# Transfers for the inverse sums, biases on GpSimd and mask logits of rank 64 in a two-layer AdaLN kernel

## The chip, the cores and the metric

The kernel runs on the 8 cores of one Trainium2 chip. Each core does two of the sixteen batch rows, and the cores don't talk to each other. The metric is the device time of one execution in microseconds (us), that of the slowest core. Times are medians of several executions; the profile is of one more execution.

## The reference, cut to what matters

All is float32. `x` has 16 rows of 256 tokens with 128 features. Two layers follow, each of two sublayers, and each sublayer is `x = x + gate * f(layernorm(x) * (1 + c) + s)`, where gate, c and s come from a conditioning vector of the row.

```python
# layer 0, first sublayer (SCAN): gated recurrence over the tokens, then an output product with a bias
g = sigmoid(x @ Wg + bg);  h_t = (1 - g_t) * h_(t-1) + g_t * x_t;  out = h @ Wout.T + bout
# layer 0, second sublayer (CHOOSE): feed-forward in which a mask picks 1 of 64 in each of 8 groups
lr = xf @ m1                                   # 128 -> 64
mask_logits = lr @ m2 + mb                     # 64 -> 512 = 8 groups of 64
pick = argmax over each group;  mid = relu(xf @ w1 at the picks);  res = mid @ (w2 at the picks) + b2
# layer 1, first sublayer (ATTEND): causal attention, 16 heads of 64, rotary q and k
probs = softmax(causal(q @ k.T / 8));  out = (probs @ v) @ wo.T
# layer 1, second sublayer (GELU): low-rank feed-forward
out = gelu(x @ U1 @ V1 + b1) @ U2 @ V2 + b2
```

## The kernel before

Each engine has one instruction stream, written out by hand, and semaphores order the streams. The order of the calls in each stream is thus the order of work, and a stream stops at a wait until it is met. A core's two rows (row 0 and row 1) are staggered: while one is in a sublayer's products, the other is normalised. A row's 256 tokens are two tiles of 128.

**Normalising.** VectorE finds mean and variance, GpSimd takes the power -1/2 (`find_rstd`), VectorE normalises to `xn`, TensorE transposes (`to_d_major`), and VectorE or ScalarE scales and shifts to `hT` (`modulate`). After the products VectorE multiplies by the gate (`apply_gate`) and adds to x (`add_step`).

**Front (up to 46 us).** Loads are issued by SyncE, ScalarE and GpSimd. TensorE runs a few filler products (`keep_warm`), the modulation and gate products, then per row `find_z` (gate of the recurrence), `scan_bias` and `scan_out`, then `mask_bias` and `find_logits`, `turn_hits`, `find_hidden`, `find_first`, `feed_bias` and `feed_out`. A bias is put into PSUM by a product of a matrix with a row of ones and a matrix whose first row is the bias (lines 867, 878, 908, 997). The mask weights m1 and m2 are first multiplied to one 128x512 matrix (line 937, copied out by ScalarE at 721), so that the logits are one product of the 128 features.

**Attention (46 to 116 us).** A unit u is a pair of heads of one row; there are 16. The loop over u in TensorE's stream (line 1134) does `turn(u)`, `project(u + 4)`, `scores(u + 2)`, `weigh(u)`, `fill_slot(u)` (a slice of the values v) and `project_out(u - 1)`. `turn` transposes the exponentials (6 transposes) and, after a wait for VectorE, the inverse sums spread to 64 columns a head (2 transposes at line 1061). ScalarE copies both to `turned` (line 752). `weigh` multiplies with the values, and VectorE scales the result by the inverse sums from `turned` (`scale_heads`, line 493), from which `project_out` adds into one bank. VectorE also swaps and multiplies for the rotary embedding, finds the row maxima and inverts the sums (`invert`, line 481: a reciprocal and a shuffle that spreads it); GpSimd multiplies by sine and adds (lines 620 and 629); ScalarE takes the exponentials. Buffers go round: three score banks, two turn banks, four places for probs and turned, two for inv and oT.

**Tail.** The transposes, normalising and modulation of GELU row 0 are done within the last units (`to_d_major(GELU, 0)` after unit 12). After the last output product come `down_bias`, `up` and `down` of row 0 and of row 1, and the output stores on SyncE.

## Time and profile before

| | us |
|---|---|
| median of 3 timed runs | 128.64 (128.59 to 128.97) |
| the profiled execution's own time | 129.64 |
| its span on the slowest core (0) | 127.8 |
| spans of the other cores | 125.0 to 126.7 |
| TensorE busy | 118.2 (93%) |
| VectorE busy | 87.1 (68%) |
| ScalarE busy | 70.1 (55%) |
| GpSimd busy | 60.3 (47%) |

Busy time counts overlapping instructions of an engine once; TensorE's includes each product's way through the array, so a busy TensorE isn't one at its peak. The time of an execution is the span and 1.84 us around it. In the rows further down, L and a number is a line of the kernel, PEld is TensorE's load of weights, `<-` names what an instruction reads or waited for, and SPq, ACTq and POOLq are the issues of transfers.

### The profile page before, as it was taken

To read this page: it belongs to the slowest core of one execution; us is meant where nothing else is said; L and a number is where in the kernel's file an instruction comes from. 1 tells how busy PE (TensorE), PEld (TensorE's weight loads), DVE (VectorE), ACT (ScalarE), POOL (GpSimd) and SP (SyncE) were. 2 spreads that over 40 slices of the span, in tenths; PEclk is the share of its full clock that TensorE was granted. 3 is DMA by queue.
4 is the path that set the end of the run, shared out by engine and by line. 5 is a ranking of instruction groups with operands and counts; after the bars stand their busy time and mean duration, and the time that the engine had idled before them with its cause. 6 is when DMAs were issued, how large, how long until landed. Compare 5 with 4: busy or idle time off the path is not lost.

```text
span 127.8 us, 2512 instructions; the slowest of 8 cores (125.0 to 127.8 us)
## 1 busy us (share of the span) xinstructions
PE 118.2 (93%) x772; PEld 86.2 (67%) x772; DVE 87.1 (68%) x348; ACT 70.1 (55%) x218; POOL 60.3 (47%) x64
## 2 busy tenths in 40 slices
PE   5989979999999988799999999999999997969991
PEld 1545746876585855576886787688678765748991
DVE  6545668655779779986787669869766983914411
ACT  3122570373126626757855865685586576954450
POOL 4243170202434919968597867487588750000200
PEclk9999999999999999999999999999999999999999
DMA  3588997000000000000000000000000000000011
GB/s 77 109 209 249 283 294 297 12 0 0 0 0 0 0 0 5 3 0 3 0 3 5 0 0 0 5 0 3 3 0 5 0 0 0 0 0 5 0 44 41
DMA packets 3459, 5.28 MB, mean 41 GB/s; under 512 B 979, under 2 KB 2389, under 8 KB 3446
## 3 DMA queue, kind: packets, MB, share of 16 engines
q1 hardware_dynamic: 2948, 4.99, 13.3%
q0 software_dynamic: 64, 0.13, 0.6%
q8 instruction: 6, 0.10, 0.4%
q10 hardware_dynamic: 434, 0.00, 0.2%
q14 instruction: 7, 0.06, 0.1%
HBM read 4.86 MB, written 0.26 MB: 40 GB/s over the span
## 4 chain that ended last, share of the span: by engine, by line
PE 78%; DVE 7%; DMA 5%; ACT 4%; issue 3%; SPq 1%; POOL 1%; DVEq 0%; ACTq 0%
PE bank L1028 10%; PE bank L1076 10%; PE bank L1044 9%; PE bank L1014 7%; PE bank L1056 7%; PE bank L1102 6%; DMA x<-in_x_dram 5%; PE bank L883 3%; PE bank L888 3%; PE bank L1007 3%; PE bank L917 3%; PE bank L994 3%; PE bank L1061 3%; ACT turned L752 2%; PE bank L879 2%
## 5 line engine op out<-in xcount | busy, mean ns | idle before, releaser
L620 POOL TENSOR_TENSOR rope_b<-rope_s,rope_tab 128x512 f32<-128x512 f32 x16 | 20.4, 1273 | 18.4 <-DVE rope_s L457 16.6
L584 POOL TENSOR_TENSOR rstd<-var_eps,minus_half 128x2 f32<-128x2 f32 x8 | 5.9, 740 | 32.6 <-DVE var_eps L317 32.5
L629 POOL TENSOR_TENSOR qk<-rope_a,rope_b 128x512 f32<-128x512 f32 x15 | 19.1, 1276 | 1.2
L752 ACT ACTIVATE turned<-bank 128x512 f32<-128x512 f32 x32 | 17.4, 596 | 2.7 <-PE bank L1061 2.5
L1028 PE MATMUL bank<-hT,w_attn 128*128 128x256 f32 x64 | 16.7, 383 | 1.1 <-DVE rope_a L460 1.1
L1076 PE MATMUL bank<-turned,val 128*64 128x256 f32 (+1 forms) x128 | 13.9, 338 | 1.6 <-ACT turned L752 1.6
L761 ACT ACTIVATE probs<-bank,nmax 128x256 f32<-128x256 f32 x32 | 15.4, 481 | 0.0
L1044 PE MATMUL bank<-qk 64*128 64x128 f32 (+1 forms) x128 | 14.8, 350 | 0.1
L478 DVE CUSTOM_DVE_ANT_0 bank<-bank,causal 128x256 f32<-128x256 f32 x32 | 14.8, 464 | 0.0
L1076 PEld LDWEIGHTS bank<-turned,val 128*64 128x64 f32 x128 | 8.0, 136 | 8.9 <-issue 6.7
L759 ACT ACTIVATE probs<-bank,nmax 128x128 f32<-128x128 f32 x32 | 11.8, 370 | 3.8 <-DVE nmax L478 3.8
L1056 PE MATMUL bank<-ident,probs 128*128 128x128 f32 x96 | 13.2, 273 | 0.0
L1028 PEld LDWEIGHTS bank<-hT,w_attn 128*128 128x128 f32 x64 | 11.0, 190 | 2.5 <-DVE rope_s L457 1.3
L773 ACT ACTIVATE val<-bank 128x256 f32<-128x256 f32 x12 | 4.6, 383 | 14.5 <-PE bank L1014 14.5
L1044 PEld LDWEIGHTS bank<-qk 64*128 64x128 f32 x128 | 8.4, 186 | 5.5 <-issue 4.1
L457 DVE STREAM_SHUFFLE rope_s<-bank 128x512 f32<-128x512 f32 x16 | 11.7, 729 | 0.0
L476 DVE CUSTOM_DVE_ANT_0 bank<-bank,causal 128x128 f32<-128x128 f32 x32 | 9.4, 294 | 2.9 <-PE bank L1044 2.9
L1056 PEld LDWEIGHTS bank<-ident,probs 128*128 128x128 f32 x96 | 11.0, 141 | 0.4 <-issue 0.3
L460 DVE TENSOR_TENSOR rope_a<-bank,rope_tab 128x512 f32<-128x512 f32 x16 | 10.8, 675 | 0.0
L1014 PE MATMUL bank<-w_attn,hT 128*128 128x256 f32 (+1 forms) x28 | 10.5, 458 | 0.0
L505 DVE TENSOR_TENSOR oT<-bank,turned 128x256 f32<-128x256 f32 x16 | 6.7, 419 | 3.7 <-PE bank L1076 3.7
L457 DVE LOAD_MASK_SELECT rope_s<-bank x16 | 0.2, 14 | 11.8 <-PE bank L1028 11.7
(117 smaller groups left out, 228.5 us busy)
## 6 DMA issues: line engine op xcount, KB each, us to landing
w_attn<-in_w_attn_dram SPq DMA_DIRECT2D x3, 512.0 KB, 8.2
wmod<-in_wmod_dram SPq DMA_DIRECT2D x4, 192.0 KB, 7.1
w<-in_w_dram SPq DMA_DIRECT2D x2, 256.0 KB, 6.7
rope_tab<-in_rope_dram SPq DMA_DIRECT2D x1, 512.0 KB, 9.0
woT<-in_woT_dram SPq DMA_DIRECT2D x1, 512.0 KB, 11.3
x<-in_x_dram SPq DMA_DIRECT2D x2, 128.0 KB, 4.4
out_dram<-x SPq DMA_DIRECT2D x2, 128.0 KB, 1.7
m<-in_m_dram SPq DMA_DIRECT2D x1, 128.0 KB, 7.6
```

The source lines that it names most:

```text
L457: dve.stream_shuffle(rope_s[:, u % 2, :], project_bank(u)[:, :], SWAP).then_inc(swapped, 1)
L478: dve.tensor_tensor_reduce(s[:, P:3 * P], s[:, P:3 * P], causal[:, :], -1.0, FAR, ALU.add, ALU.min, nmax[:, h % 4, 1:2]).then_inc(nmax_don ...
L620: pool.tensor_tensor(rope_b[:, u % 2, :], rope_s[:, u % 2, :], rope_tab[:, 2:4, :].rearrange("p a t -> p (a t)"), ALU.mult)\
L629: pool.tensor_tensor(qk[:, u % QK_DEPTH, :], rope_a[:, u % 2, :], rope_b[:, u % 2, :], ALU.add)\
L752: act.activation(turned[:, h % 4, :], turn_bank(u, side)[:, :], ACT.Copy).then_inc(turned_out, 1)
L759: act.activation(probs[:, h % 4, 0:P], s[:, 0:P], ACT.Exp, bias=nmax[:, h % 4, 0:1], scale=-1.0, accum_out=rsum[:, h % 4, 0:1])
L761: act.activation(probs[:, h % 4, P:3 * P], s[:, P:3 * P], ACT.Exp, bias=nmax[:, h % 4, 1:2], scale=-1.0, accum_out=rsum[:, h % 4, 1:2]).th ...
L1014: return pe.matmul(psum, hT[:, r, tok], w_attn[:, 2, cols], start=True, stop=True)
L1028: last = pe.matmul(project_bank(u)[:, i * T:(i + 1) * T], w_attn[:, i, cols], hT[:, r, :], start=True, stop=True)
L1044: last = pe.matmul(score_bank(h)[:, at], pair[:, queries], pair[:, keys], start=True, stop=True)
L1056: pe.transpose(turn_bank(u, side)[:, cols], probs[:, h % 4, cols], ident[:, :])
L1076: last = pe.matmul(weigh_bank(u)[side, kt * P:T], val[:, t, kt, head * DH:(head + 1) * DH], turned[:, h % 4, 2 * kt * P:(2 + kt) * P], sta ...
```

## The change

Four things are changed.

1. *Inverse sums by transfers* (units 0 to 13). VectorE's `invert` does the reciprocal alone. SyncE stores the 128x4 numbers to a scratch tensor in DRAM, transposed (each number its own piece of 4 bytes), waits for the store, and loads each head's row of 256 numbers into 64 partitions of `inv_rows`. `scale_heads` reads that. TensorE's two transposes of the inverse sums stay for units 14 and 15, and ScalarE's copy is 384 columns for the others.
2. *The weighing an iteration later.* In iteration u TensorE does `weigh(u - 1)` and `project_out(u - 2)`, VectorE `scale_heads(u - 2)`; the steps of GELU row 0 within the loop move an iteration on as well.
3. *Biases by GpSimd.* The bias products go. ScalarE loads the three biases spread to all partitions; GpSimd multiplies them by the gates (`gate_bias`) and adds them to x (`add_bias`) once x has been normalised; VectorE's adds to x wait for that.
4. *Mask logits in two steps.* The product of m1 and m2 goes. `reduce_h` takes the features to 64, ScalarE copies them to `hm` (`hm_out`), of which one more row is ones, and `find_logits` multiplies by m2 with the bias as a row more. `scan_out(1)` stands ahead of the logits of row 0, VectorE's `find_gate(SCAN)` ahead of `gated_input(0)`, and there are two filler products in place of one.

```diff
+            for u in range(SPREAD_BY_DMA):          # SyncE, SPREAD_BY_DMA = 14
+                sp.wait_ge(inverted, u + 1)
+                if u >= 2:
+                    sp.wait_ge(s_inv_rows[u % 2], 16 * 2 * (u // 2))
+                sp.dma_start(inv_row[u % 2].ap().rearrange("h j p -> p h j"), inv[:, u % 2, :, :],
+                             allow_slow_non_contiguous=True).then_inc(s_inv_row, 16)
+                sp.wait_ge(s_inv_row, 16 * (u + 1))
+                if u >= 2:
+                    sp.wait_ge(oT_out, u - 1)
+                for h in range(2):
+                    sp.dma_start(inv_rows[h * DH:(h + 1) * DH, u % 2, :],
+                                 inv_row[u % 2].ap().rearrange("h j p -> h (j p)")[h:h + 1, :].to_broadcast([DH, T]))\
+                      .then_inc(s_inv_rows[u % 2], 16)
...
             def invert(u):
                 dve.wait_ge(exp_done, 2 * u + 2)
                 if u >= 2:
+                    dve.wait_ge(s_inv_row, 16 * min(u - 1, SPREAD_BY_DMA))
+                if u >= SPREAD_BY_DMA + 2:
                     dve.wait_ge(turned_ps, 2 * (u - 2) + 2)
...
+                if u >= SPREAD_BY_DMA:
+                    dve.wait_ge(inverted, u + 1)
+                    dve.stream_shuffle(inv_wide[:, u % 2, :, :] ...
...
             def scale_heads(u):
+                if u < SPREAD_BY_DMA:
+                    dve.wait_ge(s_inv_rows[u % 2], 16 * 2 * (u // 2 + 1))
+                    inverse = inv_rows[:, u % 2, :].rearrange("p (j t) -> p j t", j=NT)
+                else:
+                    inverse = turned[:, heads, 3 * P:4 * P]
...
             for u in range(UNITS - 1):              # VectorE
-                if u >= 1:
-                    scale_heads(u - 1)
-                if u == PAIRS + 1:
+                if u >= 2:
+                    scale_heads(u - 2)
+                if u == PAIRS + 2:
                     apply_gate(ATTEND, 0, bank[OUT_BANK][:, 0:T])
...
-                if u == UNITS - 5:
+                if u == UNITS - 4:
                     dve.wait_ge(each["x"][0], nth("x", ATTEND))
                     find_stats(GELU, 0)
                     find_moments(GELU, 0)
-                if u == UNITS - 4:
+                if u == UNITS - 3:
                     normalise(GELU, 0)
-                if u == UNITS - 3:
+                if u == UNITS - 2:
                     modulate(GELU, 0, bank[0][:, 0:T])
...
+            def gate_bias(n):                       # GpSimd
+                pool.wait_ge(gate_done, n + 1)
+                pool.tensor_tensor(bias_gated[:, BIASED.index(n), :, :], gate[:, n, :, :],
+                                   bias[:, BIASED.index(n), :].unsqueeze(1).to_broadcast([P, ROWS, D]), ALU.mult)\
+                    .then_inc(bias_gate_in, 1)
+            def add_bias(n, r):
+                pool.wait_ge(bias_gate_in, BIASED.index(n) + 1)
+                pool.wait_ge(each["xn"][r], nth("xn", n))
+                pool.tensor_tensor(row_tiles(r), row_tiles(r),
+                                   bias_gated[:, BIASED.index(n), r, :].unsqueeze(1).to_broadcast([P, NT, D]), ALU.add)\
+                    .then_inc(each["biased"][r], 1)
...
+            act.dma_start(bias[:, :, :], a["bias"].to_broadcast([P, 3, D])).then_inc(s_bias, 16)
...
                 if u >= 2:                          # ScalarE, turned_to_sbuf
-                    act.wait_ge(oT_out, u - 1)
-                act.activation(turned[:, h % 4, :], turn_bank(u, side)[:, :], ACT.Copy).then_inc(turned_out, 1)
+                    act.wait_ge(oT_ps, u - 1)
+                cols = slice(0, (3 if u < SPREAD_BY_DMA else 4) * P)
+                act.activation(turned[:, h % 4, cols], turn_bank(u, side)[:, cols], ACT.Copy).then_inc(turned_out, 1)
...
+            def reduce_h(r):                        # TensorE
+                pe.wait_ge(each["h"][r], nth("h", CHOOSE))
+                pe.matmul(bank[5][0:RANK_MASK, 0:T], m1[:, :], hT[:, r, :], start=True, stop=True)\
+                  .then_inc(L[CHOOSE]["hm_ps"][r], 1)
             def find_logits(r, j):
-                pe.wait_ge(each["h"][r], nth("h", CHOOSE))
-                pe.matmul(bank[1 + 2 * r + j][:, :], hT[:, r, j * P:(j + 1) * P], m12[:, :], start=False, stop=True)\
+                pe.wait_ge(L[CHOOSE]["hm"][r], 1)
+                pe.matmul(bank[1 + 2 * r + j][:, :], hm[:, r, j * P:(j + 1) * P], m2_bias[:, :], start=True, stop=True)\
...
-                weigh(u)                            # TensorE, loop over units
+                if u >= 1:
+                    weigh(u - 1)
                 fill_slot(u)
-                if u >= 1:
-                    project_out(u - 1)
-                if u == UNITS - 4:
+                if u >= 2:
+                    project_out(u - 2)
+                if u == UNITS - 3:
                     to_d_major(GELU, 0, halves(bank[0]))
             turn(UNITS - 2)
-            project_out(UNITS - 3)
+            project_out(UNITS - 4)
             pe.wait_ge(each["h"][0], nth("h", GELU))
             turn(UNITS - 1)
+            project_out(UNITS - 3)
             weigh(UNITS - 1)
```

## Rows read from the trace of the kernel before

**Rows 1.** The page's head line.
```profile
span 127.8 us, 2512 instructions; the slowest of 8 cores (125.0 to 127.8 us)
```

**Rows 2.** Windows, one unit: stretch, length, busy us of engines, clock, DMA share, GB/s.
```profile
70.48:74.95 4.47, 4.47 (x37) 3.39 (x35) 3.33 (x17) 3.08 (x12) 4.00 (x5) 1.00 0.00 0
```

**Rows 3.** Chain that ended last, the transposed inverse sums: start us, us, what.
```profile
71.14 0.22 PE bank L1061 x2
```

**Rows 4.** Timeline within one unit: start us, us, engine, line, operation.
```profile
74.07 0.17 DVE L487 RECIPROCAL inv<-rsum 128x4 f32<-128x4 f32 x1
...
74.79 0.82 PE L1056 MATMUL bank<-ident,probs 128*128 128x128 f32 x6
...
75.22 0.42 DVE L505 TENSOR_TENSOR oT<-bank,turned 128x256 f32<-128x256 f32 x1
...
75.53 0.21 ACT L761 ACTIVATION_READ_ACCUMULATOR probs<-bank,nmax 128x1 f32 x1
...
76.62 0.93 PE L1044 MATMUL bank<-qk 64*128 64x128 f32 x8
```

**Rows 5.** Issues of transfers: KB each, median us from issue to landing.
```profile
out_dram<-x SPq DMA_DIRECT2D x2, 128.0 KB, 1.7
...
cT<-in_cT_dram ACTq DMA_DIRECT2D x1, 2.0 KB, 2.8
wg<-in_wg_dram ACTq DMA_DIRECT2D x1, 0.5 KB, 3.8
```

**Rows 6.** Timeline, one issue of a transfer on SyncE.
```profile
1.16 0.42 SPq L268 DMA_DIRECT2D wmod<-in_wmod_dram  x1
```

**Rows 7.** Timeline, the inverse sums of unit 1, with the idle time before.
```profile
53.30 0.44 PE L1061 MATMUL bank<-ident,inv_wide 128*128 128x128 f32 x2 [0.78 <-DVE inv_wide L489]
```

**Rows 8.** Chain that ended last, pieces of the front.
```profile
11.27 1.71 PE bank L937 x2
12.97 0.59 PE bank L874 x4
...
28.96 0.86 PE bank L879 x2
```

**Rows 9.** Timeline of VectorE in the front of core 0.
```profile
7.89 0.48 DVE L306 BATCH_NORM_STATS2 stats<-x 128x6 f32<-128x128 f32 x2 [1.81 <-DMA x<-in_x_dram]
...
11.56 0.69 DVE L398 TENSOR_TENSOR_SCAN scanned<-keep,gh 128x256 f32<-128x256 f32 x1
```

**Rows 10.** Windows, the stretch from 6 to 8 us.
```profile
6.00:8.00 2.00, 2.00 (x8) 1.43 (x9) 0.19 (x2) 0.66 (x2) 0.00 (x0) 1.00 0.93 206
```

**Rows 11.** Groups by shape: count, busy us, mean ns, idle us before.
```profile
L372 DVE TENSOR_REDUCE top<-bank 128x8 f32<-128x512 f32 x4 | 2.8, 690 | 2.1 <-PE bank L883 2.1
...
L693 ACT ACTIVATE gate_size<-bank 128x256 f32<-128x256 f32 x4 | 1.6, 396 | 0.0
...
L299 POOL TENSOR_TENSOR x<-x,step 128x256 f32<-128x256 f32 x1 | 0.7, 734 | 0.0
```

**Rows 12.** Timeline of the tail.
```profile
101.61 0.82 PE L1056 MATMUL bank<-ident,probs 128*128 128x128 f32 x6
...
108.51 0.30 DVE L476 CUSTOM_DVE_ANT_0 bank<-bank,causal 128x128 f32<-128x128 f32 x1 [1.94 <-PE bank L1044]
...
110.29 0.53 DVE L332 TENSOR_SCALAR hT<-bank,modT 128x256 f32<-128x256 f32 x1
...
114.90 0.87 PE L1076 MATMUL bank<-turned,val 128*64 128x256 f32 x8 [1.16 <-ACT turned L752]
...
119.27 0.60 DVE L324 TENSOR_SCALAR xn<-x,mean_var,rstd 128x128 f32<-128x128 f32 x2 [0.81 <-POOL rstd L584]
```

**Rows 13.** Chain that ended last, the first of two down_bias products.
```profile
117.00 0.43 PE bank L999 x2
```

**Rows 14.** Timeline of TensorE in the front of core 7, with idle time before.
```profile
8.70 0.67 PE L864 MATMUL bank<-hT,wg 128*128 128x256 f32 x2 [1.63 <-DVE hT L332]
...
11.35 0.68 PE L874 MATMUL bank<-woutT,scanned 128*128 128x128 f32 x4 [0.69 <-DVE scanned L398]
```

More of the change, by code:

```diff
@@ L37 @@
 SCAN, CHOOSE, ATTEND, GELU = range(4)
+BIASED = (SCAN, CHOOSE, GELU)
 V_COLS = 256
@@ L43 @@
 AHEAD = 4
+SPREAD_BY_DMA = 14
 QK_DEPTH = 4
@@ L146, in program @@
         inv = sb("inv", [P, 2, 2, NT])
+        inv_rows = sb("inv_rows", [P, 2, T])
+        inv_row = [nc.dram_tensor(f"inverse_row_{i}", [2, NT, P], F32) for i in range(2)]
         inv_wide = sb("inv_wide", [P, 2, NT, 2 * DH])
@@ L171, in program @@
         s_out = sem("output_stored")
+        s_inv_row = sem("inverse_rows_stored")
+        s_inv_rows = [sem(f"inverse_rows_loaded_{i}") for i in range(2)]
         filler_set = sem("filler_set")
@@ L200, in program @@
                    ("stats", "aggr", "eps", "rstd", "xn", "xT", "h", "gated", "x")}
-        COUNTED["y"] = (SCAN, CHOOSE, GELU)
+        COUNTED |= {"y": BIASED, "biased": BIASED}
         each = {n: by_row(n) for n in COUNTED}
@@ L273, in _ @@
             sp.dma_start(row_tiles(1), a["x"][:, NT:2 * NT, :]).then_inc(s_x[1], 16)
-            for dst, name in ((m1T, "m1T"), (m2, "m2")):
-                sp.dma_start(dst[0:DH, :], a[name]).then_inc(s_m12, 16)
+            sp.dma_start(full(m1), a["m1"]).then_inc(s_mask_w, 16)
             sp.wait_ge(cleared, 1)
-            sp.dma_start(bias[0:1, :], a["bias"]).then_inc(s_bias, 16)
+            sp.dma_start(m2_bias[0:RANK_MASK + 1, :], a["m2_bias"]).then_inc(s_mask_w, 16)
             load_modulation(CHOOSE)
@@ L298, in add_step @@
             engine.wait_ge(each["gated"][r], nth("gated", n))
+            if n in BIASED:
+                engine.wait_ge(each["biased"][r], nth("biased", n))
             engine.tensor_tensor(row_tiles(r), row_tiles(r), step[:, r, :, :], ALU.add).then_inc(each["x"][r], 1)
@@ L602, in _ @@
             find_rstd(SCAN, 1)
+            pool.wait_ge(s_bias, 16)
+            gate_bias(SCAN)
+            add_bias(SCAN, 0)
+            add_bias(SCAN, 1)
             pool.wait_ge(s_ident, 16)
@@ L610, in _ @@
             find_rstd(CHOOSE, 1)
+            gate_bias(CHOOSE)
+            add_bias(CHOOSE, 0)
+            add_bias(CHOOSE, 1)
             find_rstd(ATTEND, 0)
@@ L669, in _ @@
                 if u == PAIRS + 7:
-                    for r in range(ROWS):
-                        pool.tensor_tensor(b2_gated[0:1, r, :], b2[:, :], gate[0:1, GELU, r, :], ALU.mult)\
-                            .then_inc(b2_gate_in, 1)
+                    gate_bias(GELU)
             find_rstd(GELU, 0)
+            add_bias(GELU, 0)
             find_rstd(GELU, last_row)
+            add_bias(GELU, last_row)
         @block.scalar
@@ L906, in find_first @@
                         last.then_inc(L[CHOOSE]["first"][r], 1)
-            def feed_bias(r):
-                pe.matmul(bank[FEED_Y[r]][:, 0:T], ones[:, :], bias[:, F:F + D].unsqueeze(1).to_broadcast([P, NT, D]),
-                          start=True, stop=False)
             def feed_out(r, half):
@@ L917, in feed_out @@
                         last = pe.matmul(bank[FEED_Y[r]][:, j * P:(j + 1) * P], hid[:, r, c, j * P:(j + 1) * P], w2[:, c, :],
-                                         start=False, stop=(c == FC - 1 and j == NT - 1))
+                                         start=(c == 0 and j == 0), stop=(c == FC - 1), skip_group_check=True)
                 if half == 1:
@@ L947, in _ @@
             modulation_products(ATTEND)
-            pe.wait_ge(m12_copied, 1)
-            keep_warm(5, 1)
+            keep_warm(5, 2)
             to_d_major(CHOOSE, 0, halves(bank[4]))
             modulation_products(GELU)
+            pe.wait_ge(s_mask_w, 32)
+            reduce_h(0)
+            pe.wait_ge(L[SCAN]["keep"][1], 1)
+            scan_out(1)
+            pe.wait_ge(L[SCAN]["keep"][0], 1)
             find_logits(0, 0)
-            pe.wait_ge(L[SCAN]["keep"][0], 1)
-            mask_bias(0, 1)
             find_logits(0, 1)
-            pe.wait_ge(L[SCAN]["keep"][1], 1)
-            scan_bias(1)
-            scan_out(1)
             pe.wait_ge(narrow, 1)
@@ L977, in _ @@
             feed_out(0, 1)
-            pe.wait_ge(each["gated"][1], nth("gated", SCAN))
-            mask_bias(1, 0)
             to_d_major(CHOOSE, 1, halves(bank[0]))
@@ L982, in _ @@
             low_rank(4, 1)
+            pe.wait_ge(uv_copied, 1)
+            reduce_h(1)
+            pe.wait_ge(each["gated"][1], nth("gated", SCAN))
             find_logits(1, 0)
             pe.wait_ge(uv_copied, 2)
-            mask_bias(1, 1)
             find_logits(1, 1)
@@ L1127, in _ @@
             pe.wait_ge(L[CHOOSE]["hid"][1], 2)
-            feed_bias(1)
             for half in range(2):
```

129 lines of the change are left out of this document (52 added, 77 removed).

## The prediction

> **What bounds the kernel now.** I read the spans first: core 0 sets the time with 127.8 us, and the quickest core needs 125.0 [rows 1]. Then the chain that ended last: most of its pieces are TensorE work. So I looked at the sixteen attention units, the longest stage, by windows: in the one from turn(5)'s start to turn(6)'s, TensorE is busy 4.47 of 4.47 us, while VectorE has 3.33, ScalarE 3.08, GpSimd 4.00 (this is its fullest unit) and the DMA engines a share of 0.00 [rows 2]. The pace of a unit is therefore TensorE's sum of products, and of the pieces in the chain the two transposes of the widened inverse sums take 0.22 us [rows 3]. A shorter product stream shortens a unit only until another wait ends last, so the next view was the timeline of one unit, for the slack of the others [rows 4]. Last come the front (to 46 us) and the tail (from turn(12) on), where the chain changes engine often.
>
> **The change part by part.** The sum is made against the profiled execution: 129.64 us, of which the span of core 0 is 127.8 us and 1.84 us lie around it. It is 1.00 us above the median of the three timed runs, 128.64; I take the same saving off both.
>
> (a) Steady units. For units 0 to 13 the two inverse transposes go: 0.22 us of TensorE each [rows 3]. A unit becomes 4.47 - 0.22 = 4.25 us, if nothing else fills the gap. The nearest other wait is scores(u+2) for the exponentials: the last read of a sum starts at 75.53 and takes 0.21, so these are done at 75.74, and the product starts at 76.62 [rows 4]. That is 0.88 us, of which 0.33 is the weight load's own lead; 0.33 to 0.55 remains after taking off 0.22 and the hand-over. Enough. VectorE loses the shuffle and ScalarE copies 384 columns in place of 512, so both get looser. GpSimd's 4.00 us fits under 4.25. From turn(2) to turn(12) are ten units: -2.2 us. Below, the bound is nothing gained (0.0); above, 14 x 0.22 = 3.1.
>
> (b) The path that replaces them. SyncE stores inv (128 partitions x 4 numbers) to DRAM, waits for it, and issues two loads that spread each row over 64 partitions. No row of before shows a store in pieces of 4 bytes. Nearest are the 2 KB load of cT, 2.8 us, and the 128 KB output store, 1.7 us; a load of pieces of 4 bytes (wg) took 3.8 us, but while the DMA engines were full [rows 5]. I take 2.8 us for store and load each, since cT has the same bytes and found quiet engines, and keep 1.7 and 3.8 as ends. An issue on SyncE takes 0.42 us [rows 6]. SyncE's own cycle per unit is then 2.8 + 2 x 0.42 + 0.1 for wake-ups = 3.7 us, under 4.25, and nothing else is behind it in SyncE's queue until the output at 122 us. Latency: the inverse of the sums starts at 74.07 and takes 0.17, so it ends 0.55 us ahead of turn(u) at 74.79; the scaling at 75.22 comes 0.43 after a turn [rows 4], and will be that of two iterations on. So the answer has 0.55 + 2 x 4.25 + 0.43 = 9.5 us; store, issues and load need 2.8 + 0.1 + 0.84 + 2.8 = 6.5. Hidden, cost nothing, with 3.0 us to spare. Uncovered, it costs by SyncE's cycle (first rival). The waits that the path adds on VectorE (invert for the store of two units earlier) and on SyncE (loads for scale(u-2)) are met earlier still.
>
> The Trainium skill ("DMA: Bandwidth & Descriptors", rules for kernel authors) says that a last dimension that is not contiguous becomes one descriptor per element, and it puts a DMA's fixed cost at about 2.0 us; an estimate from that page would be a store of some 2 us and a cycle below the one above. The row of cT is the slower, so the sum by it would be no other.
>
> (c) The weighing an iteration later. In before, turn(1) waits at 53.30 for the inverses, 0.78 us idle ahead of the product [rows 7], behind a long queue on VectorE. That wait goes. What is late next: the rope of unit 4 (project(5) waits for it) and exps(4), which waits for GpSimd's shift of row 1. Walking the queues, project(5) starts near 51.5 and scores(3) near 53.1; weigh(0) and project_out(0) (0.80 and 0.44 us) are no longer ahead of turn(2), so that it starts 1.3 us earlier than the front alone gives. These 1.24 us of work are only put off and come back in (e). -1.3 us.
>
> (d) Front. Before scan_out(0), the bias product and the 128x512 product (1.71 us at the lower clock level, against 0.86 for 512 columns later) leave TensorE; scan_out(0) began at 12.97 [rows 8] and its input was ready at 11.56 + 0.69 = 12.25 [rows 9]: up to -0.6 on core 0. Against it stands the bias, now spread to 128 partitions (192 KB where before 0.5 KB), on ScalarE's queue. It runs beside the load of x row 1, for whose landing VectorE waited 1.81 us [rows 9], and 192 KB at the 206 GB/s that this stretch moved [rows 10] is 0.9 us; I take 0.5, as the two queues share, bounds 0 and 0.9. Together -0.1. Then row 0's logits: reduce_h (0.43), ScalarE's copy (0.40 for 256 columns) and two hand-overs put the first logits 1.07 us later, but the maximum and the comparison (0.69 us each [rows 11]) run one half after the other, so VectorE ends 0.75 late and find_first only 0.25 late, and the 0.43 us of feed_bias go: -0.15. In row 1 a mask bias of 0.86 us [rows 8] leaves the stream ahead of the transposes; 0.65 of it is lost waiting for the copy of hm, and the rest in part behind VectorE's normalise: -0.05 more. The last feed_bias, 0.43, is on the chain: -0.4. Front from 17 us on: -0.6. GpSimd's added bias operations cost 0.73 us each, as its add of a step does [rows 11]; they fall where it waits for VectorE (add_bias(SCAN,1) ends near 13.9, and its next rstd is due at 15.6). Nothing; uncovered, one costs 0.73.
>
> (e) Tail. From turn(12) to weigh(15) took 114.90 - 101.61 = 13.29 us. Now the transposes of GELU row 0 wait for a normalise that stands behind row_max(30), row_max(31) and invert(14). These begin 0.98 us after scores(15) starts and take 1.78 us (108.51 to 110.29) [rows 12]. I get scores(15) at 4.9 after turn(12), the normalise done at 8.2, turn(14) at 8.5 (as before), but with weigh(13) and project_out(12) behind it: weigh(15) at 13.9. +0.6.
>
> (f) End. Two down_bias products of 0.43 us go [rows 13]; the second row's normalised input is ready at 119.27 + 0.60 = 119.87 [rows 12], 2.87 us after the output products end at 117.00, which takes back 0.3. -0.55.
>
> (g) TensorE's clock. On core 7 the engine idles 1.63 us before find_z and only 0.69 before scan_out [rows 14], with the bias and mask products ahead of that gap. These go, and find_z (0.43 us) stands alone between gaps of 1.6 (2.1 with the later x) and 11.35 - 8.70 - 0.43 = 2.2 us. The granted clock is 2.4 GHz there now; core 0 shows 1.2 GHz until about 12.97 [rows 8]. I expect some cores to fall back or stay low there, at about 1 us (doubled scan_out, transposes and gate products, in part behind VectorE). +0.9; bounds 0 and 5.
>
> The Trainium skill ("TensorE: Matmul & The Clock Gate", practical rules) warns against long gaps between bursts of matmuls, since the clock then drops to half. It speaks against this change in the front, where the filler was one product more, not the 1.7 us that left.
>
> Sum: -2.2 -1.3 -0.1 -0.6 +0.6 -0.55 +0.9 = -3.25 us: 126.4 profiled, 128.64 - 3.25 = 125.4, said as 125.5 us.
>
> **The rivals.** *SyncE becomes the pacemaker (slower).* It decides from a store of 3.3 us on, where its cycle passes 4.25. At wg's 3.8 us the cycle is 4.8; the latency of 7.5 us leaves 2.0 spare, used up after four units, and ten more units at +0.55 give +5.5: 131.0 us. For it: 512 separate pieces, and a store that must be confirmed in DRAM. Against: idle DMA engines [rows 2].
>
> *The clock stays at 1.2 GHz through the choosing of row 0.* From 17 to 25 us the stream holds some 5.8 us of products; at half rate up to 5 us more, half of it behind VectorE: +3: 128.5 us. For it: core 0 as it was. The page named above points the same way.
>
> *The gap of 0.22 is filled anyway* by exponentials or rope, and the unit stays at 4.47: 125.5 + 2.2 = 127.7 us. For it: only 0.3 to 0.5 us of slack; against: three engines get shorter too.
>
> **How the numbers follow.** Forecast 0.58, own range 124.3 to 127.0; SyncE 0.10; clock 0.14; gap filled 0.13; the rest, 0.05, is better than all. The measurement can tell 0.3% (0.4 us) from no change. Slower: SyncE and about a fifth of the clock case, 0.13; same, the rest of the clock case near 128.6, 0.06; faster 0.81. The range for 8 in 10: 124.2 to 128.6; it takes in the filled gap and half of the clock case.
>
> **What would show it.** Turn to turn at 4.25 us with TensorE full; no idle on VectorE before oT for a DMA; store to landing of 2 to 3 us; turn(2) about 2 us earlier; an idle piece of over 1 us on TensorE before GELU's first transposes; x row 1 landing later; and pitch of find_z and scan_out at either level. The forecast is wrong if a unit lasts over 4.4 us, if VectorE waits for inv_rows, or if the products after 13 us run at half rate for more than 4 us.

## The result, and the profile after

The changed kernel takes 317.95 us (median of four runs, 313.8 to 320.7), where the kernel before, on the same chip, takes 128.68 us. Some executions of any kernel here run some per cent longer on one half of the chip, so the ratios, their intervals and the medians of the experiments below take only the others: for the change 313.8 and 315.3 us, 2.44 times as long as before (interval 2.432 to 2.456). The forecast was 125.5 us and the range ended at 128.6. Every core takes long alike, 305.9 to 312.0 us.

The page of the slowest core, 0 (the rows of part 2 give busy tenths in 40 slices of the span; part 4 gives the shares of the chain that ended last):

```profile
span 312.0 us, 2492 instructions; the slowest of 8 cores (305.9 to 312.0 us)
...
PE   7599898627025716109250902653250524130496
...
PEclk9659999966557565655575565656565565555568
DMA  5960000020102001000206040205204010310301
...
DMA 74%; PE 13%; SPq 5%; DVE 3%; issue 2%; ACT 2%; DVEq 0%
DMA inverse_row<-inv 72%; SPq L300 5%; DMA x<-in_x_dram 2%; PE bank L1031 1%; PE bank L1023 1%; PE bank L931 1%; PE bank L1103 1%; PE bank L1053 1%; PE bank L926 1%; PE bank L915 1%; PE bank L955 1%; DVE hid L399 1%; PE bank L890 1%; PE ban
```

Before, most of the chain was TensorE, and a unit had no idle piece [rows 2]. Now 72% of the chain is one kind of transfer, the store of the inverse sums. TensorE works in bursts, and between them its clock falls. Yet the DMA engines are nearly idle too.

The chain of core 0 from the first store on (start, us, what):

```profile
47.43 0.19 DVE inv L499
...
47.63 17.85 DMA inverse_row<-inv
...
65.50 0.51 SPq L300
...
66.05 0.59 SPq L300
...
66.69 14.37 DMA inverse_row<-inv
```

Its waits (engine, line waited for and releaser; us in total, times, longest):

```profile
DVE oT L522 <- DMA inv_rows<-inverse_row: 111.6, 14, 12.1
...
DVE inv L499 <- DMA inverse_row<-inv: 82.9, 12, 12.2
```

The first store is issued when the inverses are ready, and is confirmed 17.85 us later, where 2.8 us were taken [rows 5]. The two loads follow, and SyncE issues the next store at once, since its inverses have long been ready. The fourteen stores account for 223.5 us of the chain, 16 us each. VectorE meets the path from both sides: it waits for the loaded rows before it scales, and for the store two units back before it inverts again.

What the DMA engines did for that first store (its window, 47 to 66 us):

```profile
DMA  0005000000300000000000000000000000000000
GB/s 0 0 0 4 0 0 0 0 0 0 34 0 0 0 0 0 0 0 0 0 0 0 0 0 0 0 0 0 0 0 0 0 0 0 0 0 0 0 0 0
DMA packets 529, 0.02 MB, mean 1 GB/s; under 512 B 528, under 2 KB 528, under 8 KB 528
```

The 528 small packets all ran in one slice of half a microsecond, at 48.4; the other packet, at 51.8, is one of instructions. Nothing else moves until the store is confirmed at 65.5. The time is neither the issue nor the packets of the DMA engines; it lies between the last packet and the confirmation.

The first stores of the eight cores show a second thing, since each core's loads are issued as soon as its store is confirmed:

| core | 0 | 1 | 2 | 3 | 4 | 5 | 6 | 7 |
|---|---|---|---|---|---|---|---|---|
| store issued at | 47.63 | 47.06 | 46.90 | 46.42 | 48.10 | 46.40 | 46.76 | 46.55 |
| us to the first load | 17.9 | 7.6 | 18.4 | 7.7 | 17.3 | 7.7 | 18.5 | 8.9 |

In each pair (0 and 1, 2 and 3, and so on) the core that issued first had its store in 7.6 to 8.9 us, and the other got its own 9.8 to 11.4 us after that. The stores of two neighbouring cores stand in line. By the Trainium skill ("HBM Reference", its opening) the memory is shared between pairs of cores; the table agrees with that.

### The profile page after: what moved, and what is told of

It reads as the page before. It is cut to its first block, busy times and chain, and to the rows that moved or that the text cites. A ratio compares the mean times of both kernels' runs of the same rounds, so it can differ in the third digit from the quotient of the medians.

```text
span 312.0 us, 2492 instructions; the slowest of 8 cores (305.9 to 312.0 us)
## 1 busy us (share of the span) xinstructions
PE 149.1 (48%) x727; PEld 108.2 (35%) x727; DVE 85.3 (27%) x316; ACT 69.3 (22%) x219; POOL 65.9 (21%) x71
## 4 chain that ended last, share of the span: by engine, by line
DMA 74%; PE 13%; SPq 5%; DVE 3%; issue 2%; ACT 2%; DVEq 0%
DMA inverse_row<-inv 72%; SPq L300 5%; DMA x<-in_x_dram 2%; PE bank L1031 1%; PE bank L1023 1%; PE bank L931 1%; PE bank L1103 1%; PE bank L1053 1%; PE bank L926 1%; PE bank L915 1%; PE bank L955 1%; DVE hid L399 1%; PE bank L890 1%; PE bank L1129 1%; PE bank L878 1%
## 5 line engine op out<-in xcount | busy, mean ns | idle before, releaser
L1103 PE MATMUL bank<-turned,val 128*64 128x256 f32 (+1 forms) x128 | 24.1, 525 | 129.1 <-issue 128.9
L1103 PEld LDWEIGHTS bank<-turned,val 128*64 128x64 f32 x128 | 13.3, 212 | 140.8 <-issue 140.7
L522 DVE TENSOR_TENSOR oT<-bank,inv_rows 128x256 f32<-128x256 f32 x14 | 5.9, 424 | 111.6 <-DMA inv_rows<-inverse_row 111.6
L499 DVE RECIPROCAL inv<-rsum 128x4 f32<-128x4 f32 x16 | 2.8, 176 | 83.5 <-DMA inverse_row<-inv 82.9
L1081 PE MATMUL bank<-ident,probs 128*128 128x128 f32 x96 | 19.8, 364 | 10.2 <-DVE hT L346 10.2
L797 ACT ACTIVATE turned<-bank 128x384 f32<-128x384 f32 (+1 forms) x32 | 15.1, 505 | 39.0 <-PE bank L1088 35.8
L804 ACT ACTIVATE probs<-bank,nmax 128x128 f32<-128x128 f32 x32 | 11.7, 366 | 45.9 <-DVE nmax L488 45.8
L1053 PE MATMUL bank<-hT,w_attn 128*128 128x256 f32 x64 | 20.2, 446 | 1.9 <-DVE rope_a L470 1.9
L1081 PEld LDWEIGHTS bank<-ident,probs 128*128 128x128 f32 x96 | 17.1, 197 | 11.0 <-DVE hT L346 10.5
L1039 PE MATMUL bank<-w_attn,hT 128*128 128x256 f32 (+1 forms) x28 | 15.8, 660 | 0.0
L1053 PEld LDWEIGHTS bank<-hT,w_attn 128*128 128x128 f32 x64 | 13.9, 240 | 4.1 <-DVE rope_s L467 2.3
L467 DVE STREAM_SHUFFLE rope_s<-bank 128x512 f32<-128x512 f32 x16 | 11.7, 730 | 0.0
```

What stands on the lines that cost most here:

```text
L467: dve.stream_shuffle(rope_s[:, u % 2, :], project_bank(u)[:, :], SWAP).then_inc(swapped, 1)
L797: act.activation(turned[:, h % 4, cols], turn_bank(u, side)[:, cols], ACT.Copy).then_inc(turned_out, 1)
L1039: return pe.matmul(psum, hT[:, r, tok], w_attn[:, 2, cols], start=True, stop=True)
L1053: last = pe.matmul(project_bank(u)[:, i * T:(i + 1) * T], w_attn[:, i, cols], hT[:, r, :], start=True, stop=True)
L1081: last = pe.transpose(turn_bank(u, side)[:, cols], probs[:, h % 4, cols], ident[:, :])
L1103: last = pe.matmul(weigh_bank(u)[side, kt * P:T], val[:, t, kt, head * DH:(head + 1) * DH], turned[:, h % 4, 2 * kt * P:(2 + kt) * P], sta ...
```

## The experiments

Three questions: what makes the store slow (theory A: its 4-byte pieces meet in one place of memory; rival B: each of the 512 pieces costs the same wherever it goes); what the change is worth without the stores; and which of its other parts cost what.

### The store by itself

Fourteen stores beside the kernel before, which nothing reads:

```diff
+    for u in range(14):
+        sp.wait_ge(inverted, u + 1)
+        sp.dma_start(<packed | plain | line64 | line512>, b1)      # 128 x 4 numbers
+        sp.wait_ge(s_probe, 16 * (u + 1))
```

> The kernel before, with 14 transfers more on SyncE that nothing else waits for; SyncE waits for each and starts the next at the next unit's inverse. Units 0-2: the changed kernel's store (512 numbers of 4 bytes, each its own piece, rows packed); 3-5: the same 2 KB as 128 pieces of 16 bytes; 6-8: 512 pieces, each in a 64-byte place of its own; 9-11: 512 pieces, each 512 bytes apart; 12-13: the load that spreads 1 KB over 64 partitions. Theory A (the many pieces that share a line in DRAM block each other): 11 to 18 us for 0-2, about 2 to 3 us for the rest, the 512-byte ones too. Theory B (a price per piece, wherever it lands): 11 to 18 us for 0-2, 6-8 and 9-11, 3 to 5 us for 3-5. Theory C (only the changed kernel's circumstances made them slow, as stores queue behind loads): about 3 us for all.

Measured: 158.12 us (one execution, as in all four runs of this part), against 128.8. SyncE's waits on core 4:

```profile
SPq L305 <- DMA packed<-b: 19.5, 1, 19.5
...
SPq L302 <- DMA packed<-b: 9.4, 1, 9.4
SPq L307 <- DMA line<-b: 5.0, 2, 2.6
SPq L305 <- DMA plain<-b: 4.1, 2, 2.3
```

The packed form, that of the change (L302), makes SyncE wait up to 19.5 us. On this core the same 512 pieces take at most 2.6 us when each number has 64 bytes to itself (L307), and 128 pieces of 16 bytes (L305) 2.3 to 4.0. The longest of both on any of the eight cores were on core 0:

```profile
SPq L305 <- DMA plain<-b: 8.8, 2, 6.4
SPq L307 <- DMA line<-b: 6.3, 2, 4.5
```

The 6.4 us fell beside a packed store of the neighbour (core 1 had its last one out from 79.93 to 99.17, and core 0's first plain store was issued at 94.04). The number of pieces is not the cost: B falls. But the kernel lost 29 us, beside stores that no other engine waits for. The chain on core 4:

```profile
54.59 6.29 another core or an unknown queue
...
71.45 9.35 another core or an unknown queue
...
91.60 9.30 another core or an unknown queue
```

The first instruction of VectorE after the second of these pieces, in its timeline:

```profile
80.83 0.30 DVE L502 CUSTOM_DVE_ANT_0 bank<-bank,causal 128x128 f32<-128x128 f32 x1 [9.37 <-remote]
```

The engines come to a stand while packed stores are out. On core 4 they go on as its own is confirmed (SyncE issues its next at 60.85, 80.45 and 100.42), on core 0 about as the neighbour's is. During the second piece the DMA engines carry one packet, of instructions, and nothing else. That the engines were waiting for instructions to be fetched is a guess; it is not shown.

> The same 14 transfers, with the program on one core alone, which does its two rows; the other rows of the output are a copy of x. Theory A and B (the store is slow by itself): durations as on eight cores within a fifth. Theory D (the cores' small writes get in each other's way in DRAM): 512 pieces take under half of the eight-core time.

On one core (133.91 us) the packed stores take 8.6, 11.7 and 11.4 us from issue to next issue, the 16-byte and 64-byte forms 1.4 to 2.7, and no engine stalls as above. So 9 to 12 us belong to the store itself, and on eight cores nearly as much again to the neighbour's.

> The kernel before with 14 further transfers from a 128x4 tensor of 32-bit numbers, one for each unit, used by nobody; SyncE waits for each before the next. Units 0 to 2: 128 numbers packed side by side in DRAM (16 in each 64 bytes); units 3 to 5: 256 packed; units 6 to 8: the 512 packed numbers go to one row of on-chip memory, in four transfers; units 9 to 11: 128 numbers 16 bytes apart in DRAM (4 in each 64 bytes); unit 12: 512 packed in DRAM; unit 13: the same 512 read back in pieces of 4 bytes. Theory A (what is slow is that pieces of several DMA engines go to one 64-byte place of DRAM): time goes with the pieces, so about 5 us for 128 packed and 9 to 10 us for 256, against the 19 us of 512; to on-chip memory under 4 us, 16 bytes apart somewhere between 2 and 4 us, and the read under 4 us. Theory B (each piece of 4 bytes costs the same wherever it goes; the 64-byte places were cheap for another reason): 128 numbers 16 bytes apart cost as much as 128 packed, and 512 into on-chip memory or read back as much as 512 packed.

```profile
SPq L304 <- DMA packed<-b: 53.2, 3, 18.9
...
SPq L323 <- DMA back<-packed: 14.2, 1, 14.2
SPq L317 <- DMA packed<-b: 9.2, 1, 9.2
SPq L301 <- DMA packed<-b: 7.3, 1, 7.3
SPq L314 <- DMA plain<-b: 5.1, 1, 5.1
SPq L311 <- DMA plain<-b: 4.7, 2, 2.6
...
SPq L308 <- DMA in_row<-b: 1.4, 1, 1.4
```

These are SyncE's waits on core 0 (L301: 128 numbers packed, L304: 256, L314 and waited for at L317: 512); the execution took 200.21 us. A wait is only what is left of a store when SyncE comes to wait for it: the 7.3 us of L301 are the end of a store that was out for 17 us. The issues themselves tell the whole, since each waits for the store before:

```profile
42.78 0.33 SPq L301 DMA_DIRECT2D packed<-b  x1
...
51.03 0.33 SPq L301 DMA_DIRECT2D packed<-b  x1
...
68.18 0.32 SPq L301 DMA_DIRECT2D packed<-b  x1
85.16 0.38 SPq L304 DMA_DIRECT2D packed<-b  x1
...
167.88 0.37 SPq L314 DMA_DIRECT2D packed<-b  x1
177.57 0.37 SPq L317 DMA_DIRECT2D back<-packed  x1
```

I had expected time in proportion to the pieces. Instead 128 packed numbers took 8.25 us where core 0 was the first of its pair, and 17.15 and 16.98 behind the neighbour's; 512, issued ahead of the neighbour's, took 9.69. What counts is how densely they lie: 128 numbers 16 bytes apart (plain) cost 2.6 to 5.1 us of waiting, and stores into on-chip memory 1.4. The read back looked as slow as a store (14.2 us), but only on cores whose neighbour was storing just then: core 1 issued its packed store at 170.69 and had it at 188.87, core 0's read was out from 177.57 to 192.24; core 1's own read, after both, took 3.2 us. Reading small pieces is cheap; a neighbour's packed store blocks the reader.

How large is a "place"? Eight stores of 16 numbers a unit:

```diff
+        place = (near, far, own)[u // 4]    # 64-byte runs adjacent | 512 bytes apart | each number 64 bytes apart
+        for g in range(8):
+            sp.dma_start(place.ap()[g, 0:16, 0:1], b1[16 * g:16 * g + 16, 0:1])
```

> The kernel before with 12 further groups of stores, one group a unit, each of eight transfers of 16 numbers of 4 bytes (from 16 partitions), used by nobody, and SyncE waits for the group. Units 0 to 3: the eight runs of 64 bytes adjacent (512 bytes in all); units 4 to 7: each run of 64 bytes 512 bytes from the next; units 8 to 11: each number 64 bytes from the next. Eight issues take SyncE about 4 us and a landing 1.4 us, so about 5.5 us is the floor. Theory A64 (writes to one 64-byte place come one after another): the first two arrangements both 9 to 18 us, the third at the floor. Theory A512 (to one place of 512 bytes): only the first above the floor. Theory C (what is slow is one transfer whose own pieces meet, not pieces that meet): all near the floor or all slow.

```profile
SPq L300 <- DMA near<-b: 38.3, 3, 16.7
SPq L300 <- DMA far<-b: 7.4, 4, 2.5
SPq L300 <- DMA own<-b: 2.8, 3, 0.9
```

(SyncE's waits on core 0; the execution took 186.37 us.) From the first issue of a group to that of the next, the groups took 13.3 to 23.9 us with adjacent runs, 13.2 (while core 1's adjacent ones were still out), then 9.3, 5.8 and 6.1 with runs 512 bytes apart, and 4.6 at the least with each number apart, of which the eight issues are 3.1. Sixteen numbers in one run of 64 bytes are cheap if the next run is 512 bytes off; 128 numbers within 512 bytes are not, whether one store brings them or eight. A64 and C fall, A512 stands in so far as the place is larger than 64 bytes; its size is not measured more closely. Four such rows side by side (512 numbers, 9.69 us) cost little more than one (8.25). That reads as pieces into one place being written one after another, at an estimated 0.06 us each (8.25 us over 128 pieces); the mechanism is not shown. The Trainium skill ("DMA: Bandwidth & Descriptors", Specifications) says that below 512 bytes the DMA engine reads, modifies and writes back; no run here shows that step by itself.

### The change with a cheap store, without transfers, and with free ones

```diff
-    sp.dma_start(inv_row[u % 2].ap().rearrange("h j p -> p h j"), inv[:, u % 2, :, :], ...)
+    sp.dma_start(inv_row[u % 2].ap().rearrange("h j p -> (h j p)").rearrange("(p k) -> p k", k=2 * NT),
+                 inv[:, u % 2, :, :].rearrange("p h j -> p (h j)"))
```

> The changed kernel, its store being 128 pieces of 16 bytes without the transposition, so the scale factors land in the wrong places; everything else as it is. If the store alone made the kernel slow and the rest of the forecast holds: store 2 to 3 us, 125 to 128 us. If the spreading loads are slow too (7.9 us each in the changed kernel): SyncE's cycle stays under 4.5 us but VectorE waits, 130 to 150 us. If the rest of the change has a fault of its own: over 150.

Measured: 149.52 us (1.161 times before, 1.151 to 1.170). Most of the loss is gone, and the kernel is still 16% slow. On the slowest core a store took 4.3 us in the middle (1.4 to 8.0) from its issue to that of the loads, the loads 4.8 (in the changed kernel 7.9), and SyncE came round every 5.9 us in the middle, over the 4.25 us of a unit. VectorE waited 30.8 us for the rows. So the rival's own mechanism, SyncE as the pacemaker, works at this store as it was described; the packed store only makes it far worse.

```diff
-SPREAD_BY_DMA = 14
+SPREAD_BY_DMA = 0          # all sums transposed on TensorE, nothing stored or loaded
```

> The changed kernel with all 16 units' inverse sums transposed on TensorE as before (SPREAD_BY_DMA = 0, and the wait for the turned copy on the scaling as before): the later weighing, the biases by GpSimd and the two-step logits stay. By my sum without (a): 128.64 - 3.25 + 2.2 = 127.6 us. By the rival on the clock (half clock up to 23 us in the front of every core, as the changed kernel shows): 129 to 131 us. If the remaining parts hide nothing: 128.6.

Measured: 133.23 us (1.036; 1.033 to 1.040). Even with no transfer the change loses 4.4 us. The timelines of GpSimd and TensorE on core 6, the slowest:

```profile
12.45 0.72 POOL L616 TENSOR_TENSOR bias_gated<-gate,bias 128x256 f32<-128x256 f32 x1 [3.94 <-DMA bias<-in_bias_dram]
13.25 1.40 POOL L623 TENSOR_TENSOR x<-x,bias_gated 128x256 f32<-128x256 f32 x2
...
7.11 0.67 PE L909 MATMUL bank<-hT,wg 128*128 128x256 f32 x2 [0.38 <-DVE hT L346]
9.76 0.68 PE L915 MATMUL bank<-woutT,scanned 128*128 128x128 f32 x4 [1.98 <-DVE scanned L412]
...
11.72 1.22 PE L909 MATMUL bank<-hT,wg 128*128 128x256 f32 x2 [0.18 <-ACT hT L753]
...
21.33 3.62 PE L926 MATMUL bank<-m_bias,hm 128*128 128x512 f32 x4
```

Its windows (us, then busy us and instructions of PE, PEld, DVE, ACT, POOL; granted clock, DMA share, GB/s):

```profile
8.00:12.00 4.00, 2.06 (x15) 1.87 (x16) 2.39 (x6) 1.55 (x5) 0.50 (x1) 0.92 0.59 148
12.00:16.00 4.00, 0.94 (x2) 0.22 (x2) 1.82 (x8) 2.56 (x5) 2.56 (x4) 0.50 0.97 279
16.00:20.00 4.00, 3.63 (x14) 2.69 (x14) 2.27 (x8) 0.00 (x0) 3.00 (x4) 0.50 1.00 369
20.00:24.00 4.00, 4.00 (x9) 2.03 (x8) 0.69 (x1) 0.38 (x1) 0.00 (x0) 0.50 0.58 212
```

Two things: the spread bias lands late (GpSimd waits 3.94 us for it, VectorE's add of the step waits for GpSimd, and TensorE has only 0.94 us of work from 12 to 16 us), and the clock is at 1.2 GHz from before 12 to past 24 us. It fell after the gap of 1.98 us and ahead of the idle stretch: the two products of find_z take 0.67 us at 7.11 and 1.22 us at 11.72. The four logits products take 3.62 us.

```diff
+    keep_warm(5, 6)        # six filler products behind find_z(0)
+    keep_warm(5, 4)        # four behind the transposes of the scan's row 1
```

> The kernel of e4 (all of the change but the transfers) with six filler products behind find_z(0) and four behind the transposes of SCAN row 1, where the bias products stood. If the half clock from 12 to 23 us came from TensorE's emptied front: full clock there on all cores, first logits of row 0 some 2 us earlier, 130 to 131.5 us. If the clock has another cause: no change, 133.

Measured: 132.76 us (1.031; 1.024 to 1.038), no clear gain over the 1.036 before. On three cores (1, 4 and 5) the low stretch is gone, on the others it is shorter, on the slowest from about 19 to 26 us. But the wait for the bias stayed (4.12 us on the slowest core); in the next run it is 1.8 us at the most.

```diff
+    act.dma_start(bias[:, 0, :], a["bias"][:, 0, :].to_broadcast([P, D])).then_inc(s_bias, 16)       # first of all, 64 KB
+    act.dma_start(bias[:, 1:3, :], a["bias"][:, 1:3, :].to_broadcast([P, 2, D])).then_inc(s_bias_rest, 16)   # later
```

> As e7, and the first bias (64 KB, for SCAN) is loaded by itself ahead of the sigmoid, the two others after ScalarE's gates of row 0. In e4 GpSimd waited for the biases up to 3.9 us (until 12.45 on the slowest core) and VectorE's add behind it. If that wait is the rest of the front's loss: 128 to 129.5 us, with GpSimd's first gated bias before 10.5 us on each core. If x row 1 lands as much later as this gains: as e7.

Measured: 130.44 us (1.0135; 1.011 to 1.016). With both in place, 2.8 us of the 4.4 are back. The clock still falls on three cores, on the slowest near 18.5 us, and its four logits products take 3.14 us, where they take 1.96 on core 1.

Last of this group, the transfers made free: nothing is stored or loaded, nothing transposed, and the scaling takes a constant tile, so that the kernel leaves the softmax's division out there.

```diff
-    dve.wait_ge(s_inv_rows[u % 2], 16 * 2 * (u // 2 + 1))
+    dve.wait_ge(rows_set, 1)          # inv_rows holds 0.01 everywhere
```

> The changed kernel whose transfers are gone: the sums are inverted but not stored or loaded, and in units 0 to 13 the scaling multiplies by a constant tile (so the softmax's division is left out there). No inverse transposes on TensorE in these units. This is what the whole change would take if its transfers cost nothing. The prediction says 125.5 us (a unit of 4.25 us, turn(2) about 2 us earlier). By the runs so far: 133.2 us without transfers but with all transposes, less ten to fourteen times 0.22 us if the unit shortens (step a holds): 130.2 to 131.0 us; if the gap of 0.22 is filled by another wait (third rival): 132.8 to 133.3 us.

> The same with the ten filler products and the first bias loaded ahead, which brought 133.2 to 130.44 us where the transposes were kept. If the unit shortens by 0.22: 127.4 to 128.2 us. If the gap is filled: 130.0 to 130.5 us.

Measured: 130.32 us (1.011; 1.005 to 1.016) and 127.24 us (0.985; 0.978 to 0.992), where the kernel before took 128.75. The first is what the whole change would take if its transfers cost nothing: the transfers are some 184 us of the result, and the rest of the change is a loss without them. The second shows three units of TensorE full, each of 4.25 us (columns as above; core 7):

```profile
60.59:64.84 4.25, 4.25 (x34) 3.17 (x33) 3.29 (x15) 3.04 (x12) 2.81 (x3) 1.00 0.01 2
64.84:69.09 4.25, 4.25 (x34) 3.17 (x33) 3.03 (x15) 2.76 (x12) 3.78 (x4) 1.00 0.02 4
69.09:73.34 4.25, 4.25 (x34) 3.17 (x33) 3.03 (x15) 2.76 (x12) 3.98 (x5) 1.00 0.00 0
```

### The other parts one by one

The kernel before with only the later weighing (project, scores, weigh(u-1), fill, project_out(u-2)):

> The kernel before with only the weighing, scaling and output product an iteration later (and the steps of GELU row 0 with them); inverse sums and biases as before. By my steps (c) and (e): the start gains little as long as the shuffled inverses are still waited for in turn(1), and turn(12) to weigh(15) takes 0.6 to 0.9 us more: 128.7 to 129.5 us. A rival, that the later weighing frees TensorE throughout: under 128.2.

Measured: 129.45 us (1.005; 1.001 to 1.010). turn(0) to turn(2) is 0.43 us shorter than before, and turn(12) to the first add of the end 1.12 us longer (16.54 for 15.42). The repaired change with the weighing put back in its own unit:

```diff
-    if u >= 1:
-        weigh(u - 1)
+    weigh(u)
```

> The changed kernel without transfers (all inverse sums transposed on TensorE), with ten filler products and the first bias loaded ahead as in the run before (130.44 us), and with the weighing in its own unit again as in the kernel before. What stays of the change: biases on GpSimd and logits in two steps. If the longer tail of the later weighing is what is left of the loss: 0.6 to 0.9 us less than 130.44, so 129.5 to 129.9 us. If the loss lies in the front (clock and GpSimd beside VectorE): 130.2 to 130.6 us.

Measured: 130.47 us (1.0105; 1.004 to 1.017), where it was 130.44 (1.0135) on another chip; the medians can't tell a difference of 0.5% here. The traces can: from turn(0) to the end of the last add a core takes 79.05 us, and 79.72 with the later weighing, on each of the eight cores alike (79.38 and 80.05 without and with it in the kernel before). So it costs 0.67 us in both, and the rest of the loss lies ahead of turn(0). The kernel before with the three biases on GpSimd (the first loaded early, and VectorE's `find_gate(SCAN)` ahead of `gated_input(0)`, as in the change):

> The kernel before with one part alone: the three output biases added by GpSimd (the first one loaded ahead); logits in one step of rank 128 with the mask bias as a product, weighing as before. The prediction has -0.1 for the front, about -0.4 for feed_bias gone, -0.55 for the end: 127.6 us. By what the runs so far show (half a microsecond at the front lost by GpSimd's operations beside VectorE's, 0.34 gained at the end): 128.3 to 128.9 us.

Measured: 129.83 us (1.009; 1.005 to 1.0135), worse than either expectation. On core 2, the timelines of VectorE and GpSimd:

```profile
10.60 1.03 DVE L419 TENSOR_TENSOR_SCAN scanned<-keep,gh 128x256 f32<-128x256 f32 x1
...
11.16 0.99 POOL L631 TENSOR_TENSOR x<-x,bias_gated 128x256 f32<-128x256 f32 x1
```

Two of its windows (columns as above):

```profile
18.00:20.00 2.00, 2.00 (x3) 0.76 (x3) 1.12 (x2) 0.00 (x0) 0.25 (x2) 0.50 0.95 290
20.00:22.00 2.00, 2.00 (x7) 0.93 (x6) 0.41 (x2) 0.00 (x0) 0.00 (x0) 0.68 0.63 209
```

The scan takes 1.03 us beside GpSimd's addition, 0.69 before [rows 9], and GpSimd's addition 0.99 where 0.73 was taken: the two engines slow each other. So it is on seven of the eight cores; on core 3, where the scan is over before the addition starts, it takes 0.69. Not every pair of operations does this: the scan of row 1 in the kernel before took 0.68 us beside GpSimd's operations of one input on the gate. Without the scan's bias products the clock is at its lower level for some 3.4 us on six cores, on cores 2 and 0 from about 18 and 17 us on, where the first logits are, on four others from about 11. Was it the scan's bias, or the others?

```diff
-BIASED = (SCAN, CHOOSE, GELU)
+BIASED = (CHOOSE, GELU)      # then (GELU,)
```

> The kernel before with two of the three output biases added by GpSimd, those of the two feed-forward layers; the scan's output bias stays a product on TensorE, and the order of the front up to 18 us is that of the kernel before. If what was lost with all three (130.11 us) lies in the scan's front (filler-like products gone, half clock from 17 to 21 us, GpSimd beside VectorE): the clock stays 1.00 and the time is 127.9 to 128.4 us, by 0.34 at the end and some tenths of feed_bias. If it lies in GpSimd's additions beside attention's start: 128.7 to 129.3 us.

> The kernel before with only the last bias added by GpSimd, so that down_bias's two products leave the end. The end is 0.34 to 0.55 us shorter and nothing else moves: 128.1 to 128.4 us against 128.66. If the end is set by something else: 128.5 to 128.8 us.

Measured: 128.42 us (0.9956; 0.9932 to 0.998) and 128.63 us (0.9976; 0.9952 to 1.0001), both against 128.94. The clock stays at 0.997 to 1.000 on all cores, so moving the scan's bias, with the order of the front that goes with it, is what costs: turn(0) starts at 45.6 us in the mean of the eight cores with it, at 44.0 without, and at 44.5 before. Moving the last one alone gives 0.3 us, at the edge of what can be told. The version with two biases moved beats the kernel before by 0.4%, and it is the one part of this change worth keeping as it stands.

## Why the prediction was wrong, point by point

**(b) The transfers: the step that failed.** The price of the store was taken from the load of cT, "since cT has the same bytes and found quiet engines", and the upper end, 3.8 us, from wg. The same bytes are not the same transfer: cT and wg are read from DRAM and written on chip, the store writes DRAM. Measured: 7.6 to 8.9 us where the core was first of its pair, 17.3 to 18.5 us behind its neighbour, up to 24.7 later on core 0 and 16 us in the mean, where 9.5 us were there for the whole answer. No row of before had a packed 4-byte write into DRAM, and an unseen operation was bounded by rows of another direction. Idle DMA engines were counted against the rival, but they stayed idle in the 18 us too: they say nothing of how long a store takes to be confirmed. The estimate of some 2 us from the fixed cost in the Trainium skill ("DMA: Bandwidth & Descriptors", anatomy of one DMA) fits the loose forms on one core (1.4 to 2.7 us from issue to next issue) and not this one.

The rival *SyncE becomes the pacemaker* is what happened: the ten units from turn(2) to turn(12) took 169 us on core 0, 16.9 each. Its point of decision was right in kind (with the cheap store a cycle of 5.9 us gave 149.5 us), its price wrong: 131 us forecast. It lacked that the loads also slow down (4.8 and 7.9 us, not 2.8), that two cores of a pair queue, and that TensorE's clock falls when units have gaps.

**(a) The steady unit.** Right in mechanism and size where nothing else holds it: 4.25 us per unit; turn(2) to turn(12) 42.25 us for 44.44. In the changed kernel it never showed, as the transfers held every unit. The third rival, the gap filled anyway, is refuted.

**(c) The weighing later.** -1.3 was mis-sized: turn(0) to turn(2) shrank by 0.43 us alone and by 1.00 with the transposes gone too (0.44 of which is step (a)'s). **(e) The tail** had the right sign, +0.6, and measured +1.1 alone and +0.7 with the transposes gone. Together they cost 0.67 us: the lag serves only to hide the transfers.

**(d) The front.** "GpSimd's added bias operations ... Nothing" was wrong. They wait for the bias (3.94 us), on which VectorE's add now depends, and where they fall beside the scan they slow it by 0.34 us. The bias load was priced only by what it takes from x row 1 (0.5 us), not by when it arrives itself: at the end of ScalarE's queue, beside full DMA engines.

**(g) The clock.** +0.9 was mis-sized; the second rival (1.2 GHz as row 0's logits begin) happened on every core of the changed kernel: the first logits product takes 1.06 us on each, where it takes 0.67 or less at the full clock. The gap ahead of scan_out was forecast at 2.2 us and measured 1.98; after it the granted clock is 0.50. The Trainium skill ("TensorE: Matmul & The Clock Gate", Why this matters for your kernels) warns against gaps between bursts, and the trace agrees in that. The rival that it pointed to had been given 0.14. The reading of core 0 before was right in substance: its products take nearly twice core 7's time until 12.97 us (1.91 us for the two of 512 columns at 11.06, where core 7 has 1.02), although the windows give it a granted clock of 1.00 there; the other seven cores are as quick as core 7. So core 0 was no measure of the front. Steps (d) and (g) together were put at +0.2 us ahead of turn(0), and measured +3.7 without transfers (48.2 us in the mean of the eight cores, for 44.5). They are the larger part of why the change with free transfers takes 130.3 and not 125.5 us: repairing both brings 3.1 us.

**(f) The end.** -0.33 us in place of -0.55: from the first add of the end to the last one's end 8.28 us for 8.61, with the last bias alone and with free transfers. In the version with two biases moved it was 8.64: its gain lies ahead of the end.

Added up on profiled executions, the repaired version with free transfers stands to before as follows (the slowest core of each, 7 and 0, by the starts of the same instructions): front to turn(0) +0.43, to turn(2) -1.00, ten units -2.19, tail +0.74, end -0.33: -2.35 us, and the spans are 125.4 and 127.8. In the mean of the eight cores, which isn't ruled by core 0's late front, it is +1.5 for the front and -2.8 for the rest: -1.3 us. The medians differ by 1.5 us. So a part of the saving that the forecast put at 3.25 us exists, but only behind transfers that cost nothing and a front that the change does not have.

## What to carry to other kernels

Price a transfer by its direction, the size of its pieces and where they land, and not by its bytes; if no row of the trace has the same form, its upper end is open, and a step whose forecast hangs on it should be measured alone first. A transposing store of single numbers that packs them side by side in DRAM is the worst form met here; pieces of 16 bytes made it about four times cheaper here (4.3 us for 16), a place of its own for each number did as well in the probes, and even then the round trip through DRAM must fit into the unit on its queue. When work leaves TensorE in a stretch where it already waits, count the clock that it loses with the time that it saves.

## What the runs showed of the hardware that I had not expected

- 4-byte pieces packed side by side in DRAM are confirmed after 7.6 to 11.3 us on the first core of a pair, for 128 (8.3) as for 512 of them, though the packets themselves run in about half a microsecond; 64 bytes apart the wait is 4.5 us at most, on eight cores.
- The neighbour's store waits behind it (17.3 to 18.5 us), and its small read too (14.2 us for 3.2).
- While such stores are out on eight cores, engines that need nothing from them stall for up to 9.35 us (core 4; 10.92 on core 2); on one core that did not happen. Whether it is the fetch of instructions stays open, as does why the neighbour must wait.
- GpSimd and VectorE side by side slow each other: a scan of 0.69 us took 1.03, an addition of 0.73 took 0.99; a scan beside operations of one input did not.
